# Early item chunks in an attention kernel: five visits of two chunks in place of ten visits of one

**Trace summary.** One profiled execution on the slowest core, in us unless ns is written; L12 is line 12 of the kernel. 1 busy time (PEld: TensorE's weight loads), 2 busy tenths in 40 slices (PEclk: granted clock), 3 DMA queues, 4 the chain that ended last, 5 costly groups with the idle time before them and its releaser, 6 DMA issues.

```text
span 395.1 us, 5808 instructions; the slowest of 8 cores (392.8 to 395.1 us)
## 1 busy us (share of the span) xinstructions
PE 378.7 (96%) x1737; PEld 270.9 (69%) x1737; DVE 279.0 (71%) x1062; ACT 244.3 (62%) x691; POOL 57.7 (15%) x82
## 2 busy tenths in 40 slices
PE   7999999999999999999999999999999999999960
PEld 5988887786886887686886887686886894333320
DVE  2388887787689598787889698787689887222242
ACT  2287778577676678677676678667685764022231
POOL 4066112112021122112100000000000000331000
PEclk8999999999999999999999999999999999999985
DMA  7993976556638665456738863426634799999908
GB/s 192 328 350 94 301 217 212 168 173 194 214 129 288 224 213 204 160 169 241 251 119 264 270 212 109 143 84 213 226 103 154 218 299 329 331 341 338 335 31 307
DMA packets 18128, 86.46 MB, mean 219 GB/s; under 512 B 4752, under 2 KB 5680, under 8 KB 9008
## 3 DMA queue, kind: packets, MB, share of 16 engines
q1 hardware_dynamic: 15504, 81.19, 62.8%
q0 software_dynamic: 1584, 3.23, 2.7%
q10 hardware_dynamic: 1008, 1.66, 1.5%
HBM read 81.26 MB, written 4.81 MB: 218 GB/s over the span
## 4 chain that ended last, share of the span: by engine, by line
PE 95%; DMA 1%; ACT 1%; DVE 0%; ACTq 0%; issue 0%
PE k_ps L881 68%; PE logit_ps L940 22%; PE k_ps L905 2%; PE score_ps L923 1%; DMA ue_raw<-ue_l 1%; ACT logits L640 1%; PE score_ps L951 0%; PE logit_ps L951 0%; ACT logits L631 0%; ACTq L644 0%; DVE logits L832 0%; PE logit_ps L960 0%; PE score_ps L993 0%; ACT chunk_factor L635 0%; DVE chunk_scale L851 0%
## 5 line engine op out<-in xcount | busy, mean ns | idle before, releaser
L564 ACT ACTIVATE k_ps<-k_ps,q_t 128x200 f32<-128x200 f32 (+20 forms) x348 | 101.2, 352 | 31.5 <-PE k_ps L881 31.1
L701 DVE SCALAR_TENSOR_TENSOR weighted<-k_ps,cat_ve,weighted 128x512 f32<-128x512 f32 (+3 forms) x78 | 56.8, 728 | 51.4 <-ACT weighted L574 36.7
L940 PE MATMUL logit_ps<-items,cat_ve 128*64 128x512 f32 (+1 forms) x416 | 86.5, 569 | 0.0
L717 DVE CUSTOM_DVE_ANT_0 x<-x,attn 128x200 f32<-128x200 f32 (+16 forms) x336 | 82.8, 310 | 0.0
L881 PE MATMUL k_ps<-x_hi_other,ue_hi 128*128 128x512 f32 (+2 forms) x196 | 75.8, 387 | 0.0
L881 PE MATMUL k_ps<-x_hi_now,ue_hi 128*128 128x512 f32 x192 | 75.7, 394 | 0.0
L881 PE MATMUL k_ps<-x_lo_other,ue_hi 128*128 128x512 f32 (+2 forms) x196 | 75.4, 385 | 0.0
L881 PE MATMUL k_ps<-x_hi_other,ue_lo 128*128 128x512 f32 (+2 forms) x196 | 75.4, 385 | 0.0
L881 PE MATMUL k_ps<-x_hi_now,ue_lo 128*128 128x512 f32 x192 | 74.8, 390 | 0.0
L881 PE MATMUL k_ps<-x_lo_now,ue_hi 128*128 128x512 f32 x192 | 74.8, 390 | 0.0
L940 PEld LDWEIGHTS logit_ps<-items,cat_ve 128*64 128x64 f32 x416 | 28.2, 137 | 52.8 <-issue 52.3
(11 more groups left out here) (122 smaller groups left out, 376.2 us busy)
## 6 DMA issues: line engine op xcount, KB each, us to landing
items<-items_l SPq DMA_DIRECT2D x48, 1024.0 KB, 11.4
x<-x_l SPq DMA_DIRECT2D x22, 1024.0 KB, 6.9
probs_out<-logits SPq DMA_DIRECT2D x7, 256.0 KB, 4.9
mask_bias<-logits POOLq DMA_DIRECT2D x1, 1562.5 KB, 11.6
mask_now<-mask_bias POOLq DMA_DIRECT2D x12, 128.0 KB, 6.5
we_raw<-we_l SPq DMA_DIRECT2D x4, 256.0 KB, 9.5
x<-x_second_l SPq DMA_DIRECT2D x2, 512.0 KB, 11.1
items<-items_end SPq DMA_DIRECT2D x4, 212.0 KB, 23.3
```

The costliest lines, as they stand in the source:

```text
L564: made = nc.scalar.activation(th[:, m, cols], th[:, m, cols], ACT.Tanh, bias=q_t[:, m, row:row + 1])
L701: nc.vector.scalar_tensor_tensor(w, th[:, m, cols], ve[:, m:m + 1], w, ALU.mult, ALU.add).then_inc(weighted_made, 1)
L717: made = nc.vector.tensor_tensor_reduce(xs, xs, attn_of(t)[:, cols], 1.0, 0.0, ALU.mult, ALU.add, pooled)
L940: made = nc.tensor.matmul(logit_ps[side * B:(side + 1) * B, bank, 0:w], cat[:, half * KT + k], items[slot][:, k, side, 0:w], start=(opens ...
```

**Timings so far.**

| what | us |
|---|---|
| measured runs: median (lowest, highest) | 415.89 (396.24, 416.36) |
| the profiled execution's own time | 396.91 |
| span of its slowest core (all eight) | 395.1 (392.8 to 395.1) |
| TensorE busy | 378.7 (96%) |
| VectorE busy | 279.0 (71%) |
| ScalarE busy | 244.3 (62%) |

**Computes.**

```
q = last_memory @ We.T                                   # 512 x 512
k = einsum('bsh,ih->bsi', all_memory, Ue)                # 512 x 200 x 512
score = einsum('bsh,h->bs', tanh(q[:, None, :] + k), Ve[0])
attn = softmax(score, axis=1)
ctx = einsum('bs,bsh->bh', attn, all_memory)
logits = concatenate([ctx, last_memory], axis=1) @ item_matrix_transpose   # 1024 x 12500
logits = logits.at[rows, mask].set(-1e9)
return softmax(logits, axis=1)
```

**Change tried.** The early chunks keep their order and number. Chunks 0 and 1 are multiplied behind block 4, 2 and 3 behind block 8, and so on behind 13, 17 and 21; chunk 10 stays alone behind block 25. VectorE copies both chunks of a visit in its work on the next block. The queue of loads is ordered by `step_of`, so some item loads change places in it.

```diff
-    step_of = [2 + (n * (STEPS - 3)) // (EARLY - 1) for n in range(EARLY)]
-    early_after = {t: n for n, t in enumerate(step_of)}
-    assert len(early_after) == EARLY and max(early_after) < STEPS
+
+    VISITS = (4, 8, 13, 17, 21, STEPS - 1)
+    step_of = [VISITS[n // 2] for n in range(EARLY)]
+    early_after = {t: [n for n in range(EARLY) if step_of[n] == t] for t in VISITS}
+    assert EARLY == 2 * len(VISITS) - 1
...
                 if t - 1 in early_after:
-                    take_early(early_after[t - 1])
+                    for n in early_after[t - 1]:
+                        take_early(n)
...
                 keys(t, 3)
                 if t in early_after:
-                    if early_after[t] == 0:
-
-                        pe.wait_ge(q_copied, 2)
-                    products(early_after[t])
+                    for n in early_after[t]:
+                        if n == 0:
+
+                            pe.wait_ge(q_copied, 2)
+                        products(n)
```

**Forecast.** The prediction took TensorE to bound the kernel where the change acts. From 396.2 us, with five switches fewer worth 1.8 us and the added work called small, it gave 394.6 us, range 391.5 to 397.5 us.

**After the run.** Change in run time: +0.37%.

| | before | after |
|---|---|---|
| median of 16 runs each, us | 396.28 | 397.52 |
| ratio of after to before (95% interval) | | 1.0037 (1.0022 to 1.0053) |
| median of the undisturbed runs among them (11 and 14), us | 396.21 | 397.47 |
| profiled execution's own time, us | 396.91 | 397.02 |
| spans of its eight cores, us | 392.8 to 395.1 | 393.6 to 395.2 |

In some executions several cores run part of the span at a lower granted clock; "undisturbed cores" are those with a mean over 0.96, and an undisturbed execution has no others.

What follows compares the result with a forecast made beforehand.

Steps and rivals of the forecast that it cites:

- The gain: On TensorE's path, five of eleven switches between keys and items go: 5 x 0.35 us (0.13 entry, 0.22 return), 1.8 us.
- The step that failed: VectorE behind a visit: one copy more is small, since its next work waits for keys coming 5 us later.
- The idle time of VectorE: Over the span, VectorE has time to spare: it waits 36.7 us for ScalarE and 14.2 us for tanh.
- The rival named in the prediction: After double visits VectorE lags one 0.7 us copy, five times 3.5 us against 1.8 us: about 398 us; no separate chance.
- the other doubt: Item loads: asked for steps ahead, landing in 11.4 us; some slots return later, but a whole step still lies between.

**Why the prediction was wrong.**

The prediction was 394.6 us, in a range of 391.5 to 397.5 us. The 16 runs gave 397.52 us, 0.02 us above that range (the undisturbed among them 397.47 us). The ratio is 1.0037 (1.0022 to 1.0053) where 0.996 was forecast, so the kernel became slower and not faster. A "visit" below is the stretch behind a block of keys in which TensorE multiplies item chunks.

- **The gain was right.** Five switches between keys and items were put at 0.35 us each, 1.8 us in all. With the wait taken out by moving the last pair of chunks to block 22, the stretch from the scores of block 1 to the item matmuls behind the last keys took 288.49 us on core 0, where the kernel before has 290.38 us: 1.9 us. The switch itself is 0.36 us. A slip of the sum changed nothing: 396.2 - 1.8 is 394.4 us, and no term was named for the 0.2 us up to 394.6.
- **The step that failed** was that VectorE loses nothing because "its next work waits for keys that come 5 us later". That is so behind a visit. It was not asked what becomes of the blocks that lose theirs. The idle time of VectorE (36.7 and 14.2 us of waits) was taken as one sum over the span, while block 23 has work that the blocks around it do not have: VectorE joins the parts of the softmax in it, 3.5 us of work. The visit behind block 22 gave it 3.58 us for that, and even so `score_parts`, the operand of TensorE's matmul for the scores, was ready only 0.7 us before TensorE asked for it. So a term of about 2 us was put at nothing.
- **The main cause of the measured time** is the visit taken from behind block 22. Without it TensorE waits 1.8 us for the scores of block 23, on all eight cores. That lengthens the stretch by 2.1 us and takes back the whole gain (290.38 us before, 290.6 us after). Moving only this one visit to block 21 in the kernel before, with nothing paired, gave the same wait of 1.8 us and 395.55 us in place of 393.6 us (median spans of undisturbed cores). Keeping the five pairs and moving the last one to block 22 gave 391.85 us, and moving the join one block earlier instead gave 391.75 us.
- **The balance alone explains 0.2 us, and the measured difference is 1.2 us.** Most of the rest is the clock. In the wait TensorE stands still, and on 3 of 8 cores of the first profile after the change and 4 of 8 of the second its granted clock then fell to between 0.50 and 0.66 in a stretch of 2.5 us, that is, wholly or partly to the level of 1.2 GHz. It costs such a core 1.5 us (292.1 against 290.6 us). The kernel with only the visit moved has the same wait, and 1 of its 8 cores dropped. Over the profiles, 8 of 24 cores with the wait dropped there; of the 24 cores of the three kernels without it (the one before, the last pair moved to block 22, the join moved) none did, and of the 16 with eight matmuls put into the wait none did either. With these matmuls the median of the undisturbed cores fell from 395.05 to 394.1 us, on the same chip.
- The metric is the slowest core, so a drop counts where it falls on a core that is late already. In the first profile the slowest core (395.2 us) had none, in the second it had one (396.4 us). What this adds up to is an estimate: give every core of the 14 undisturbed executions of the kernel before on the second chip 0.2 us more, and 1.5 us more with a chance of 7 in 16, and the median of the slowest core rises from 395.05 to 396.4 us. Measured there were 396.3 us for the changed kernel and 395.2 us with the wait filled. The intervals of the ratios of whole executions on that chip (1.0022 with the wait, 1.0009 with it filled) overlap, so the ratios do not confirm the step by themselves. How often a core drops is left open, and so is the share of the clock in the first 16 runs, whose timed executions have no record of the clock stretch by stretch.
- The cores do not all drop: in one execution four with the same wait of 1.8 us did and four did not. The Trainium skill, page "TensorE: Matmul & The Clock Gate", section "Part 1: The HAM clock gate", says that the throttled clock is the default state, that activity releases it, and that the window in which activity is watched is "free-running", so that the same kernel may meet it in another phase. By that rule cores with the same wait may differ, and the trace agrees in that they do; the phase itself stands in no row.
- **The rival named in the prediction**, about 398 us because VectorE copies two chunks in a row behind each pair, came near the time by luck, since the mechanism was another. The four earlier pairs cost nothing: the only new wait of TensorE stands in block 24, three blocks behind the last pair. The item loads, the other doubt, were no cause either: they landed in 10.1 us instead of 11.4 us.

**What to carry to other kernels.**

Work of TensorE put between stages is also time that the other engines catch up in; before such work is moved, look at which block behind it has extra work, and at how early the operand of the next matmul was ready there (0.7 us here), not at the sum of idle time over the span. If a rare step such as this join must be done, put it behind a visit, or move it to where a visit is: either gave 1.8 us here against the kernel before. On eight cores a short wait of TensorE can cost more than its length, as the slowest core decides and some cores lose their clock behind it (8 of 24 here).

**What the runs showed of the hardware that was not expected.**

- A standstill of TensorE of 1.8 us, after at least 150 us at full clock, was enough for a drop towards 1.2 GHz on 7 of 16 cores in two executions of the changed kernel, worth 1.5 us each, and on 1 of 8 cores of the kernel with only the visit moved. Eight matmuls of 512 columns on ones, 1.99 us in all, kept the clock at 1.00 there on all 16 cores of two executions.
- Between fp32r key matmuls at 227 ns each and the item matmuls of two 64-column halves at 215 ns each (48.24 us for 224), going over and back costs 0.36 us together.
